# The same steps in another order on all five engines of a transformer block in exact fp32 parts

## The chip, the cores and the metric

The kernel runs on 8 cores of one Trainium2 chip, one launch, each core on one of the 8 sequences of the batch. Nothing is exchanged between the cores. The metric is the device time of the slowest core in microseconds (us). The engines are TensorE (PE in the profile; its weight loads are PEld), VectorE (DVE), ScalarE (ACT), GpSimd (POOL) and SyncE (SP, which here only issues DMAs).

## The reference

Per sequence (T = 1024 tokens, D = 256), with layernorm without weights in front of each part:

```python
x = x + 0.5 * ffn(layernorm(x))
x = x + attn(layernorm(x))
x = x + 0.5 * ffn(layernorm(x))
# ffn: token shift, xr = mu_r*x + (1-mu_r)*x_prev, xk likewise
#   sigmoid(xr @ W_r.T) * (relu(xk @ W_k.T)**2 @ W_v.T)
# attn: 8 heads of 64, phi(u) = elu(u) + 1, q = phi(x@W_Q.T), k = phi(x@W_K.T), v = x@W_V.T
#   S = gamma*S + k v^T;  z = gamma*z + k;  out = (q S) / (q.z + eps)   (one step per token)
#   (out * sigmoid(x @ W_g.T + b)) @ W_O.T
```

## The kernel before

Tokens are worked on in 4 groups of 256 tokens for the projections and the two ffn parts, and in 8 chunks of 128 for the attention. A step's name carries its number: in the first ffn `ffn_k:0` to `ffn_k:3` are groups 0 to 3, in the second `ffn_k:4` to `ffn_k:7`; `q:i`, `k:i`, `g:i` (queries, keys, gate) are half a group's features each; `v:c`, `scores:c`, `numer:c`, `state:c`, `project:c` belong to chunk c. A letter a or b is one half of a step.

Nearly all products are made in three passes (`three_passes`): each operand is split into a high part, rounded to fp32r, and a low part, the difference to it; the product is high x high, high x low weight, low x high weight. ScalarE makes the high parts (`w_high`, `mix_r_high`, `square_high`, `y_high`, `x_high`), VectorE or GpSimd the low parts (`w_low`, `mix_k_low`, `mix_r_low`, `square_low`, `y_low`, `x_low`) with one subtraction each. A low part is needed only in the third pass. The first two groups of ffn_k and ffn_v are multiplied directly in fp32 (L1016, L1031).

The attention is in chunks: `scores:c` multiplies keys and queries of the chunk, per head of 64 features, as 64x64 pieces (L1087); VectorE's `masked:c` multiplies with the decay mask; `numer:c` adds the S part, queries times state as 64x64 pieces (L1109, from chunk 1 on), and the at part, masked scores times values as 128x64 pieces (L1116); `outputs:c` on VectorE divides; `state:c` makes the chunk's share of the new state as 128x64 pieces (L1129), and `s_add:c` adds it. Then `y_flip` and a DMA (`y_move`), or `y_turn` on TensorE for the last two chunks, turn the result, `gated` multiplies with the gate, and `project:c` with `b_residual:c` adds it to X.

The ffn part: `stats` and `moments` (VectorE), `rstd` (GpSimd), `norm` (ScalarE or VectorE), `turn` (TensorE, L990), `turned`, `prev_k` and `prev_r` (ScalarE, token shift), `mix_k` and `mix_r` (VectorE, L788), `ffn_k`, `relu`, `square`, `ffn_v`, with `ffn_r` and `ffn_gate` beside, then `ffn_out` and `residual`. `warm` are products of zeros whose result nobody reads (L978).

The order of every engine is written out by hand in five strings (PE_ORDER, ACT_ORDER, DVE_ORDER, POOL_ORDER, SP_ORDER), and each engine works through its string strictly; semaphores hold a step until its operands are there and its targets are free. All results of TensorE but scores and numer go to a ring of four PSUM banks: the bank of a step is its place in PE_ORDER (scores, numer and warm left out) modulo four, so each step also waits until the step four places before it was read by its last reader (`emptied`, `last_reader`; for example `mix_r` for a turn, `fgate` for ffn_r, `b_residual` for project). A new PE_ORDER is therefore a new assignment of banks too.

## Time and profile before

| | |
|---|---|
| median of 3 runs | 144.03 us (143.61 to 144.1) |
| span of the profiled execution, slowest core (4) | 141.9 us |
| spans of the 8 cores | 140.4 to 141.9 us |
| busy on the slowest core: PE, PEld, DVE, ACT, POOL | 132.7, 124.1, 117.6, 90.9, 56.6 us |
| DMA moved | 10.25 MB, mean 72 GB/s |

The time counts from launch to end, the span from the first to the last instruction of a core; the span of the profiled execution is 2.1 us under the median of the times. Busy time of an engine is the union of its instructions, so overlapping ones count once. In the rows of TensorE a number behind x is a count of instructions; an fp32 product of the source is two of them. Where a row ends in square brackets, the engine stood idle that long before it, and behind the arrow is what released it.

### The profile page before, as it was taken

The numbers are of one execution on the slowest core, as the hardware profiler recorded it, in microseconds if no ns is written. First come the engines' busy times: TensorE is split into PE (matmuls) and PEld (weight loads), VectorE is DVE, ScalarE is ACT, GpSimd is POOL, SyncE is SP. The second block draws the span as 40 slices with busy tenths as digits, with TensorE's granted clock in tenths as the row PEclk, the third lists the DMA queues.
The fourth block names the chain that finished last, engine by engine and source line by source line (L and its number), as shares of the span: only waits on it lengthen the run. The fifth ranks groups of instructions, "written<-read, shape, count | busy, mean of one in ns | idle before, by whom it ended". The sixth has DMA issues, their size and how long they took to land. (4 is left out here: it accounts for less than half of the span.)

```text
span 141.9 us, 4369 instructions; the slowest of 8 cores (140.4 to 141.9 us)
## 1 busy us (share of the span) xinstructions
PE 132.7 (94%) x1636; PEld 124.1 (87%) x1636; DVE 117.6 (83%) x259; ACT 90.9 (64%) x181; POOL 56.6 (40%) x89
## 2 busy tenths in 40 slices
PE   7994996999999999999999999999999989999990
PEld 7974994999979998898989898998999889999990
DVE  1878697779978999958999887599996999869882
ACT  3188999999994566055755117080699626999840
POOL 4253077892030229704405001076614375254221
PEclk9997799999999999999999999999999999999999
DMA  4699800000036000241740343203062100000224
GB/s 129 210 291 332 291 9 7 0 0 0 5 74 140 13 0 2 44 109 35 172 101 0 79 97 89 42 5 71 10 140 64 25 0 5 0 0 5 76 74 148
DMA packets 10677, 10.25 MB, mean 72 GB/s; under 512 B 1312, under 2 KB 9248, under 8 KB 10656
## 3 DMA queue, kind: packets, MB, share of 16 engines
q1 hardware_dynamic: 10368, 9.84, 26.1%
q8 instruction: 13, 0.21, 0.7%
q10 hardware_dynamic: 288, 0.14, 0.5%
q14 instruction: 8, 0.07, 0.2%
HBM read 4.47 MB, written 1.05 MB: 39 GB/s over the span
## 5 line engine op out<-in xcount | busy, mean ns | idle before, releaser
L680 ACT ACTIVATE yh<-yg 128x512 fp32r<-128x512 f32 (+1 forms) x9 | 5.2, 583 | 16.4 <-DVE yg L921 15.5
L451 POOL TENSOR_TENSOR yl<-yg,yh 128x512 fp32r<-128x512 f32 (+1 forms) x6 | 6.8, 1128 | 16.0 <-ACT yh L680 13.9
L741 DVE BATCH_NORM_STATS2 bn<-X 128x6 f32<-128x256 f32 x24 | 9.1, 415 | 2.2 <-DMA X<-x 2.0
L861 DVE TENSOR_TENSOR at<-ps_qk,dmask 128x512 f32<-128x512 f32 x16 | 10.2, 678 | 0.0
L490 POOL TENSOR_TENSOR rs<-ve,m_half 128x2 f32<-128x2 f32 x12 | 8.3, 696 | 3.7 <-DVE ve L751 3.0
L419 POOL TENSOR_TENSOR ksl<-ksq,ksh 128x512 fp32r<-128x512 f32 (+1 forms) x4 | 4.6, 1152 | 12.2 <-ACT ksh L619 9.8
L788 DVE SCALAR_TENSOR_TENSOR mix_k<-ring,small_sb,mix_k 128x256 f32<-128x256 f32 x16 | 7.0, 477 | 2.7 <-issue 1.3
L1116 PE MATMUL ps_num<-vv,at 128*64 128x65 f32 x256 | 9.2, 224 | 0.0
L488 POOL TENSOR_TENSOR ve<-mv,ln_eps 128x2 f32<-128x2 f32 x10 | 3.2, 316 | 14.9 <-DVE mv L747 14.8
L849 DVE STREAM_TRANSPOSE raw_<-phi_k 128x512 f32<-128x512 f32 x8 | 8.9, 1110 | 0.0
L1087 PE MATMUL ps_qk<-phi_q,phi_k 64*64 64x128 f32 (+1 forms) x256 | 8.8, 255 | 0.0
L1087 PEld LDWEIGHTS ps_qk<-phi_q,phi_k 64*64 64x64 f32 x256 | 6.8, 132 | 2.2 <-issue 2.0
L429 POOL TENSOR_TENSOR X<-X,fout 128x512 f32<-128x512 f32 (+1 forms) x5 | 6.5, 1307 | 5.1 <-issue 3.3
L1116 PEld LDWEIGHTS ps_num<-vv,at 128*64 128x64 f32 x256 | 8.1, 137 | 0.5
L788 DVE SCALAR_TENSOR_TENSOR mix_r<-ring,small_sb,mix_r 128x256 f32<-128x256 f32 x16 | 7.1, 475 | 1.3 <-issue 1.2
L978 PE MATMUL ps_num<-blank 128*128 128x128 f32 x40 | 7.1, 354 | 1.1 <-DVE blank L695 1.1
L978 PEld LDWEIGHTS ps_num<-blank 128*128 128x128 f32 x40 | 6.8, 267 | 1.1 <-DVE blank L695 1.1
L990 PE MATMUL ring<-ident,xn_f 128*128 128x128 f32 x32 | 5.5, 299 | 2.3 <-ACT xn_f L532 2.1
L501 POOL TENSOR_TENSOR Sd<-S,power 128x260 f32<-128x260 f32 x6 | 3.8, 629 | 9.5 <-DVE S L874 9.5
L410 POOL TENSOR_TENSOR mixl_r<-mix_r,mixh_r 128x512 fp32r<-128x512 f32 x3 | 4.6, 1536 | 7.4 <-ACT mixh_r L593 5.2
L463 POOL TENSOR_TENSOR kd<-kt,dmask 128x512 f32<-128x512 f32 x4 | 4.3, 1063 | 7.9 <-DMA kt<-raw_ 7.9
L646 ACT ACTIVATE ex_k<-ring 128x512 f32<-128x512 f32 x8 | 4.8, 598 | 4.1 <-PE ring L954 3.7
(151 smaller groups left out, 445.5 us busy)
## 6 DMA issues: line engine op xcount, KB each, us to landing
kt<-raw_ SPq DMA_DIRECT2D x16, 128.0 KB, 2.7
yt<-raw_ SPq DMA_DIRECT2D x24, 64.0 KB, 2.2
out<-X SPq DMA_DIRECT2D x8, 128.0 KB, 2.1
X<-x SPq DMA_DIRECT2D x3, 256.0 KB, 7.2
xn_f<-xn_f SPq DMA_DIRECT2D x12, 64.0 KB, 2.1
phi_k<-w_k SPq DMA_DIRECT2D x1, 512.0 KB, 8.1
phi_q<-w_q SPq DMA_DIRECT2D x1, 512.0 KB, 9.0
qd<-w_v SPq DMA_DIRECT2D x1, 512.0 KB, 9.7
```

The source lines that it names most:

```text
L429: eng.tensor_tensor(X[:, chunks, :], X[:, chunks, :], fout[j % 2][:, z, :], ALU.add).then_inc(s_res, worth(half))
L451: eng.tensor_tensor(in_blocks(yl[c % 2], half), yg[:, :, cols_of(half)].rearrange("p n (d t) -> p n d t", t=ROWS), in_blocks(yh[c % 2], ha ...
L490: pool.tensor_tensor(rs[:, at_, :], ve[:, at_, :], m_half[:, :], ALU.pow).then_inc(s_rstd[key], 1)
L680: act.activation(in_blocks(yh[c % 2], half), yg[:, :, cols_of(half)].rearrange("p n (d t) -> p n d t", t=ROWS), ACT.Copy).then_inc(s_yh, w ...
L741: last = dve.bn_stats(bn[:, at_, z, :], X[:, Z * g + z, :])
L788: last = dve.scalar_tensor_tensor(mix[m][j % 2][:, k, :], tile("turn", j)[:, k * GT:(k + 1) * GT], mu[:, k:k + 1], mix[m][j % 2][:, k, :], ...
L849: dve.transpose(kf.rearrange("p (m d c) -> p m d c", m=BLOCKS, d=PT * Z)[:, :, 2 * h * Z:(2 * h + 2) * Z, :], qk["k"][g % 2][:, 2 * h:2 * ...
L861: last = dve.tensor_tensor(at[:, :, e, :], ps_qk[e][:, :, :], dmask[:, :, e, :], ALU.mult)
L978: pe.matmul(ps_num[:, 0, 0:P], blank[:, :], blank[:, :], start=True, stop=True)
L990: last = pe.transpose(tile(step, n)[:, out_at(z, k)], xn[:, z, k * P:(k + 1) * P], ident[:, :])
L1087: last = pe.matmul(ps_qk[e][some, d, HALF * f:P], qk["k"][par][rows, d, tokens][:, some], qk["q"][par][rows, d, tokens][:, HALF * f:P], st ...
L1116: last = pe.matmul(num(d, e)[some, :], at[:, d, e, some], vv[c % 4][:, 2 * d + e, :], start=c == 0, stop=c == 0 or d == PT - 1)
```

## The change

Only the five strings differ. No step is added or taken away; on TensorE (104 entries), ScalarE (149) and SyncE (13) each string holds the same entries in another order, and between VectorE and GpSimd 21 entries go from VectorE to GpSimd and 16 the other way, so VectorE has 178 in place of 183 and GpSimd 54 in place of 49. To GpSimd go k_decay 2 to 4, q_decay:4, mix_k_low 3, 5, 6, 7a, mix_r_low 0, 3, 5, 6, 7a, 7b, residual 0a and 6, w_low fv, k, v, and x_low 1 and 2. To VectorE go k_decay:1, q_decay 0, 6, 7, mix_k_low:7b, mix_r_low:2, residual 0b, 1, 4, 7a, square_low 3, 4, w_low fk, fr, and y_low 3 and 7b.

```diff
 PE_ORDER = """
-warm:12 turn:0 warm:8 ffn_k:0a ffn_k:0b turn:1 ffn_r:0 ffn_v:0a turn:2 ffn_v:0b ffn_k:1 ffn_r:1 ffn_v:1 b_turn:0
-ffn_r:2 turn:3 q:0 k:0 q:1 g:0 g:1 ffn_k:2 k:1 ffn_r:3 ffn_k:3 v:0 scores:0 ffn_v:2 k:2 q:2 k:3 q:3 g:2 state:0
-numer:0 scores:1 v:1 ffn_v:3 g:3 v:2 scores:2 numer:1 state:1 v:3 k:4 q:4 k:5 q:5 v:4 scores:3 numer:2 state:2 g:4
-project:0 v:5 scores:4 numer:3 state:3 q:6 k:6 v:6 scores:5 numer:4 state:4 project:1 k:7 q:7 g:5 project:2 project:3
-scores:6 numer:5 state:5 turn:4 g:6 g:7 turn:5 scores:7 numer:6 state:6 v:7 project:4 numer:7 y_turn:6 project:5
-y_turn:7 ffn_r:4 ffn_k:4 project:6 turn:6 project:7 ffn_k:5 ffn_r:5 ffn_v:4 turn:7 ffn_k:6 ffn_v:5 ffn_r:6 ffn_k:7a
+warm:12 warm:8 turn:0 ffn_k:0a ffn_k:0b turn:1 ffn_v:0a ffn_r:0 ffn_v:0b turn:2 ffn_k:1 ffn_r:1 ffn_v:1 b_turn:0
+ffn_r:2 turn:3 k:0 q:0 g:0 g:1 ffn_k:2 q:1 k:1 ffn_r:3 ffn_k:3 ffn_v:2 k:2 q:2 g:2 ffn_v:3 k:3 q:3 scores:0 v:0 v:1
+scores:1 numer:0 state:0 v:2 v:3 scores:2 numer:1 state:1 q:4 k:4 q:5 g:3 k:5 numer:2 state:2 scores:3 v:4 v:5
+scores:4 state:3 numer:3 k:6 project:0 q:6 project:1 q:7 numer:4 state:4 scores:5 k:7 g:4 g:5 state:5 numer:5 scores:6
+project:2 g:6 turn:4 project:3 v:6 v:7 numer:6 scores:7 state:6 turn:5 g:7 y_turn:6 numer:7 project:4 project:5
+ffn_k:4 y_turn:7 ffn_r:4 project:6 turn:6 project:7 ffn_k:5 ffn_r:5 ffn_v:4 turn:7 ffn_k:6 ffn_v:5 ffn_r:6 ffn_k:7a
 ffn_k:7b ffn_v:6 ffn_r:7 ffn_v:7a ffn_v:7b
 """
 ACT_ORDER = """
-decays:0 rests:0 prev_k:0 w_high:fr turned:0 prev_r:0 w_high:fv relu:0a relu:0b norm:1 mix_r_high:0 square:0b
-turned:1 prev_k:1 prev_r:1 ffn_gate:0 w_high:q mix_r_high:1 turned:2 prev_k:2 w_high:k prev_r:2 relu:1 square:1
-mix_r_high:2 b_norm:0 ffn_gate:1 w_high:g w_high:fk x_high:0 ffn_gate:2 turned:3 prev_k:3 q_neg:0 prev_r:3 q_exp:0
-mix_k_high:2 k_neg:0 k_exp:0 q_neg:1 q_exp:1 mix_r_high:3 w_high:v gates:0 mix_k_high:3 relu:2 gates:1 square:2
-k_neg:1 w_high:o ffn_gate:3 k_exp:1 square_high:2 relu:3 square:3 square_high:3 values:0 x_high:1 k_neg:2 k_exp:2
-q_neg:2 q_exp:2 q_neg:3 k_neg:3 k_exp:3 q_exp:3 b_norm:2 gates:2 values:1 x_high:2 values:2 gates:3 values:3 k_neg:4
-b_norm:3 k_exp:4 q_neg:4 y_high:0 q_exp:4 k_neg:5 q_neg:5 k_exp:5 q_exp:5 values:4 y_high:1 gates:4 x_high:3 values:5
-y_high:2 k_neg:6 q_neg:6 k_exp:6 values:6 q_exp:6 y_high:3 k_neg:7 k_exp:7 q_neg:7 q_exp:7 norm:4 gates:5 y_high:4
-turned:4 prev_k:4 norm:5 prev_r:4 turned:5 gates:6 prev_k:5 gates:7 mix_k_high:4 mix_r_high:4 prev_r:5 values:7
-y_high:5 mix_k_high:5 y_high:6 mix_r_high:5 y_high:7a ffn_gate:4 y_high:7b relu:4 square:4 turned:6 prev_k:6
-square_high:4 prev_r:6 relu:5 square:5 mix_k_high:6 mix_r_high:6 square_high:5 ffn_gate:5 turned:7 prev_k:7 prev_r:7
-relu:6 mix_k_high:7a mix_k_high:7b square:6 mix_r_high:7a mix_r_high:7b square_high:6 ffn_gate:6 relu:7a relu:7b
-square_high:7a square_high:7b ffn_gate:7
+rests:0 decays:0 prev_k:0 w_high:fk w_high:fr turned:0 w_high:fv prev_r:0 relu:0a relu:0b norm:1 mix_r_high:0
+square:0b turned:1 prev_k:1 prev_r:1 ffn_gate:0 w_high:k mix_r_high:1 turned:2 prev_k:2 relu:1 prev_r:2 square:1
+ffn_gate:1 b_norm:0 mix_r_high:2 w_high:q x_high:0 w_high:g turned:3 ffn_gate:2 prev_k:3 prev_r:3 k_neg:0 k_exp:0
+q_neg:0 mix_k_high:2 q_exp:0 gates:0 mix_r_high:3 mix_k_high:3 gates:1 relu:2 q_neg:1 square:2 q_exp:1 square_high:2
+k_neg:1 k_exp:1 x_high:1 ffn_gate:3 relu:3 square:3 w_high:v k_neg:2 square_high:3 w_high:o k_exp:2 q_neg:2 q_exp:2
+gates:2 k_neg:3 b_norm:2 k_exp:3 q_neg:3 q_exp:3 values:0 values:1 values:2 x_high:2 values:3 q_neg:4 q_exp:4 k_neg:4
+q_neg:5 b_norm:3 k_exp:4 q_exp:5 y_high:0 k_neg:5 gates:3 k_exp:5 values:4 values:5 x_high:3 y_high:1 k_neg:6 k_exp:6
+q_neg:6 q_exp:6 y_high:2 q_neg:7 q_exp:7 y_high:3 k_neg:7 k_exp:7 gates:4 gates:5 norm:4 gates:6 turned:4 y_high:4
+prev_k:4 values:6 prev_r:4 norm:5 values:7 mix_r_high:4 mix_k_high:4 turned:5 prev_k:5 y_high:5 prev_r:5 gates:7
+mix_k_high:5 mix_r_high:5 y_high:6 relu:4 y_high:7a y_high:7b square:4 square_high:4 ffn_gate:4 turned:6 prev_k:6
+prev_r:6 mix_k_high:6 relu:5 square:5 ffn_gate:5 mix_r_high:6 square_high:5 turned:7 prev_k:7 prev_r:7 mix_k_high:7a
+relu:6 mix_k_high:7b square:6 square_high:6 mix_r_high:7a mix_r_high:7b relu:7a ffn_gate:6 relu:7b square_high:7a
+square_high:7b ffn_gate:7
 """
 DVE_ORDER = """
-stats:0a stats:0b moments:0 gammas:0 norm:0a norm:0b mask:0 mix_k:0a mix_k:0b stats:1 moments:1 mix_r:0a stats:2
-mix_r:0b moments:2 square:0a mix_r_low:0 norm:2 mix_k:1 mix_r:1 ffn_out:0a residual:0a stats:3 b_stats:0a ffn_out:0b
-moments:3 mix_k:2 b_stats:0b b_moments:0 mix_r:2 norm:3 w_low:k ffn_out:1 w_low:q first_low:0 mix_k:3 mix_r:3 q_phi:0
-b_stats:1 mix_k_low:2 b_moments:1 k_phi:0 q_phi:1 k_flip:0 w_low:fv b_norm:1 mix_r_low:3 mix_k_low:3 b_flip:1 w_low:v
-k_phi:1 k_flip:1 w_low:o x_low:1 mask:1 ffn_out:2 masked:0 powers:0 k_phi:2 q_phi:2 residual:2 b_stats:2 b_moments:2
-k_phi:3 k_flip:2 s_add:0 q_phi:3 masked:1 b_flip:2 q_decay:1 ffn_out:3 outputs:0 y_flip:0 b_stats:3 outputs:1
-b_moments:3 x_low:2 k_flip:3 y_flip:1 gated:0 s_add:1 q_decay:3 masked:2 k_phi:4 b_flip:3 q_phi:4 k_flip:4 k_decay:2
-q_phi:5 k_phi:5 q_decay:4 gated:1 outputs:2 s_add:2 y_flip:2 masked:3 x_low:3 k_flip:5 k_decay:3 b_residual:0
-outputs:3 gated:2 q_decay:5 masked:4 y_flip:3 k_decay:4 s_add:3 q_phi:6 y_low:2 k_phi:6 gated:3 masked:5 s_add:4
-outputs:4 y_flip:4 b_residual:1 k_phi:7 stats:4 q_phi:7 moments:4 k_flip:6 b_residual:2 b_residual:3 stats:5 k_flip:7
-moments:5 gated:4 s_add:5 masked:6 outputs:5 y_low:4 mix_k:4 y_flip:5 mix_r:4 outputs:6 s_add:6 masked:7 gated:5
-mix_k:5 mix_r:5 b_residual:4 outputs:7 gated:6 b_residual:5 stats:6 moments:6 y_low:6 gated:7a gated:7b norm:6
-b_residual:6 mix_r_low:5 stats:7a mix_k_low:5 b_residual:7 mix_k:6 stats:7b mix_r:6 moments:7 norm:7a norm:7b
-mix_k_low:6 mix_r_low:6 ffn_out:4 square_low:5 mix_k:7a mix_k:7b mix_r:7a mix_k_low:7a mix_r:7b mix_r_low:7a
-ffn_out:5 square_low:6 residual:5 square:7a mix_r_low:7b square:7b ffn_out:6 square_low:7b residual:6 ffn_out:7a
-ffn_out:7b residual:7b
+stats:0a stats:0b moments:0 norm:0a norm:0b mix_k:0a mix_k:0b stats:1 moments:1 gammas:0 stats:2 moments:2 mix_r:0a
+mix_r:0b square:0a mask:0 w_low:fr norm:2 mix_k:1 mix_r:1 ffn_out:0a ffn_out:0b stats:3 residual:0b b_stats:0a
+b_stats:0b b_moments:0 moments:3 mix_k:2 w_low:fk mix_r:2 norm:3 mix_r_low:2 ffn_out:1 first_low:0 w_low:q residual:1
+mix_k:3 mix_r:3 b_stats:1 k_phi:0 b_moments:1 mix_k_low:2 q_phi:0 b_norm:1 b_flip:1 k_flip:0 powers:0 q_phi:1
+q_decay:0 k_phi:1 mask:1 ffn_out:2 residual:2 k_flip:1 square_low:3 q_decay:1 k_phi:2 b_stats:2 q_phi:2 b_moments:2
+w_low:o ffn_out:3 k_flip:2 masked:0 q_phi:3 k_phi:3 b_flip:2 k_flip:3 masked:1 s_add:0 outputs:0 y_flip:0 k_decay:1
+masked:2 q_decay:3 b_stats:3 s_add:1 b_moments:3 outputs:1 q_phi:4 gated:0 b_flip:3 k_phi:4 y_flip:1 q_phi:5 outputs:2
+s_add:2 masked:3 k_phi:5 k_flip:4 y_flip:2 x_low:3 gated:1 k_flip:5 s_add:3 masked:4 q_decay:5 k_phi:6 b_residual:0
+gated:2 outputs:3 q_phi:6 y_flip:3 k_flip:6 b_residual:1 q_phi:7 stats:4 y_low:2 outputs:4 gated:3 y_flip:4 s_add:4
+moments:4 masked:5 k_phi:7 q_decay:6 y_low:3 s_add:5 q_decay:7 masked:6 gated:4 b_residual:2 k_flip:7 outputs:5
+b_residual:3 stats:5 moments:5 y_low:4 y_flip:5 mix_k:4 mix_r:4 outputs:6 masked:7 s_add:6 gated:5 mix_k:5 mix_r:5
+gated:6 outputs:7 b_residual:4 b_residual:5 stats:6 y_low:6 moments:6 gated:7a gated:7b norm:6 b_residual:6 y_low:7b
+stats:7a square_low:4 b_residual:7 mix_k:6 stats:7b moments:7 mix_r:6 norm:7a norm:7b ffn_out:4 residual:4
+square_low:5 mix_k:7a mix_k:7b mix_r:7a mix_r:7b mix_k_low:7b ffn_out:5 square_low:6 square:7a residual:5 square:7b
+ffn_out:6 square_low:7b ffn_out:7a residual:7a ffn_out:7b residual:7b
 """
 POOL_ORDER = """
-rstd:0 w_low:fr rstd:1 rstd:2 mix_r_low:1 residual:0b rstd:3 b_rstd:0 mix_r_low:2 residual:1 w_low:g w_low:fk
-b_rstd:1 square_low:2 k_decay:0 b_rstd:2 square_low:3 k_decay:1 q_decay:0 s_decay:1 q_decay:2 residual:3 b_rstd:3
-y_low:0 s_decay:2 y_low:1 s_decay:3 s_decay:4 y_low:3 q_decay:6 s_decay:5 k_decay:5 rstd:4 q_decay:7 rstd:5 k_decay:6
-s_decay:6 mix_r_low:4 y_low:5 mix_k_low:4 rstd:6 y_low:7a y_low:7b square_low:4 rstd:7 residual:4 mix_k_low:7b
-square_low:7a residual:7a
+rstd:0 rstd:1 rstd:2 mix_r_low:0 residual:0a mix_r_low:1 b_rstd:0 rstd:3 w_low:k w_low:g b_rstd:1 mix_r_low:3
+mix_k_low:3 w_low:fv square_low:2 x_low:1 w_low:v b_rstd:2 q_decay:2 k_decay:0 s_decay:1 residual:3 x_low:2 s_decay:2
+b_rstd:3 k_decay:2 k_decay:3 q_decay:4 s_decay:3 y_low:0 s_decay:4 y_low:1 k_decay:4 k_decay:5 s_decay:5 rstd:4 rstd:5
+k_decay:6 s_decay:6 mix_r_low:4 mix_k_low:4 y_low:5 rstd:6 y_low:7a mix_k_low:5 mix_r_low:5 rstd:7 mix_k_low:6
+mix_r_low:6 mix_k_low:7a mix_r_low:7a mix_r_low:7b square_low:7a residual:6
 """
 
 SP_ORDER = """
-b_move:1 k_move:0 b_move:2 y_move:0 k_move:1 y_move:1 b_move:3 y_move:2 k_move:2 y_move:3 y_move:4 k_move:3 y_move:5
+b_move:1 k_move:0 b_move:2 k_move:1 y_move:0 b_move:3 y_move:1 y_move:2 k_move:2 y_move:3 y_move:4 k_move:3 y_move:5
 """
```

## Rows read from the trace of the kernel before

**Rows 1.** The page: span, engine shares, and TensorE's granted clock in 40 slices.

```profile
span 141.9 us, 4369 instructions; the slowest of 8 cores (140.4 to 141.9 us)
...
PE 132.7 (94%) x1636; PEld 124.1 (87%) x1636; DVE 117.6 (83%) x259; ACT 90.9 (64%) x181; POOL 56.6 (40%) x89
...
PEclk9997799999999999999999999999999999999999
```

**Rows 2.** TensorE in order of time, core 4, start: start us, us, instructions.

```profile
1.05 5.12 PE L978 MATMUL ps_num<-blank 128*128 128x128 f32 x24 [1.05 <-DVE blank L695]
...
6.27 0.67 PE L990 MATMUL ring<-ident,xn_f 128*128 128x128 f32 x4
...
6.77 1.95 PE L978 MATMUL ps_num<-blank 128*128 128x128 f32 x16
...
8.56 1.89 PE L1016 MATMUL ring<-mix_k,raw_ 128*128 128x256 f32 x8
...
12.56 1.09 PE L990 MATMUL ring<-ident,xn_f 128*128 128x128 f32 x4 [2.11 <-ACT xn_f L532]
...
22.74 1.96 PE L1031 MATMUL ring<-raw_,ksq 128*128 128x256 f32 x8 [1.30 <-ACT ksq L612]
```

**Rows 3.** TensorE in order of time, core 6, the start.

```profile
12.38 0.63 PE L990 MATMUL ring<-ident,xn_f 128*128 128x128 f32 x4 [2.10 <-ACT xn_f L532]
...
21.91 1.96 PE L1031 MATMUL ring<-raw_,ksq 128*128 128x256 f32 x8 [1.15 <-ACT ksq L612]
```

**Rows 4.** ScalarE in order of time, core 4, the start.

```profile
6.97 0.84 ACT L585 ACTIVATE mix_k<-ring,rest 128x255 f32<-128x255 f32 x2 [1.88 <-PE ring L990]
...
11.33 1.09 ACT L532 ACTIVATE xn_f<-X,nm,rs 128x256 f32<-128x256 f32 x2
...
16.66 1.05 ACT L526 ACTIVATE wh_q<-phi_q 128x1024 fp32r<-128x1024 f32 x1
...
21.31 0.58 ACT L603 ACTIVATE ksq<-ring 128x512 f32<-128x512 f32 x1
```

**Rows 5.** TensorE in order of time, core 4: parted and paired attention steps.

```profile
41.28 1.10 PE L1087 MATMUL ps_qk<-phi_q,phi_k 64*64 64x128 f32 x32
...
42.30 0.74 PE L954 MATMUL ring<-wh_fv,ksh 128*128 128x256 f32 x4
...
79.43 0.97 PE L1087 MATMUL ps_qk<-phi_q,phi_k 64*64 64x128 f32 x29
...
80.92 1.15 PE L1116 MATMUL ps_num<-vv,at 128*64 128x65 f32 x32
...
112.25 0.70 PE L1109 MATMUL ps_num<-S,qd 64*64 64x65 f32 x32
...
112.87 1.15 PE L1116 MATMUL ps_num<-vv,at 128*64 128x65 f32 x32
```

**Rows 6.** TensorE in order of time, core 4: the four waits behind 27 us.

```profile
67.55 0.74 PE L954 MATMUL ring<-xth,wh_k 128*128 128x256 f32 x4 [0.22 <-DVE S L874]
...
96.11 0.74 PE L954 MATMUL ring<-wh_o,yh 128*128 128x256 f32 x4 [0.30 <-DVE X L926]
...
114.43 0.63 PE L1137 MATMUL ring<-ident,y 128*128 128x128 f32 x4 [0.41 <-DVE mix_r L788]
...
126.74 0.64 PE L954 MATMUL ring<-wh_fv,ksl 128*128 128x256 f32 x4
127.47 0.67 PE L990 MATMUL ring<-ident,xn_f 128*128 128x128 f32 x4
```

**Rows 7.** VectorE in order of time, core 4, the end.

```profile
138.98 0.43 DVE L429 TENSOR_TENSOR X<-X,fout 128x256 f32<-128x256 f32 x1 [0.19 <-POOL X L429]
```

**Rows 8.** Groups of instructions by line and shape: low parts on VectorE and GpSimd.

```profile
L410 POOL TENSOR_TENSOR mixl_r<-mix_r,mixh_r 128x512 fp32r<-128x512 f32 x3 | 4.6, 1536 | 7.4 <-ACT mixh_r L593 5.2 <-issue 2.2
...
L410 DVE TENSOR_TENSOR mixl_r<-mix_r,mixh_r 128x512 fp32r<-128x512 f32 x4 | 2.7, 686 | 0.6 <-ACT mixh_r L593 0.6
```

**Rows 9.** TensorE in order of time, core 1, the late stage.

```profile
114.54 0.63 PE L1137 MATMUL ring<-ident,y 128*128 128x128 f32 x4 [1.10 <-DVE mix_r L788]
```

## The prediction

> **What bounds the kernel now.** I read the page first: its engine shares and the line of TensorE's granted clock. TensorE is busy 132.7 us of a span of 141.9 us on the slowest core [rows 1], so an order can win only TensorE's idle time, the price of TensorE changing from one form of matmul to another, and what lies before its first and behind its last product. Then I read TensorE's instructions in order of time. In the first 23 us it is not yet fed: warm-up products, the first turn at 6.27, ffn_k:0 at 8.56, a wait of 2.11 us ahead of turn:1 at 12.56, and ffn_v:1 at 22.74 [rows 2]. From some 27 us to 138 us it works with four waits worth the name: 0.22, 0.30 and 0.41 us, and 0.26 us at 127.47, where 0.73 us lie between two starts in place of the 0.47 us of other groups [rows 6]. Third, the chain of work that ended last runs over TensorE in its late part, through the ring of four PSUM banks, and ends in two adds [rows 7]. The times of the runs (144.03 us median) are 2.1 us above this span. I take that as fixed and make the sum on the span.
>
> **Part 1, the start: warm:8 moves ahead of turn:0.** Before, 24 instructions (warm:12) run from 1.05, turn:0 comes at 6.27 and 16 more (warm:8) take 6.77 to 8.56 = 1.79 us behind it [rows 2]. Now all 40 come first, so turn:0 is about 1.6 us later, 7.9 us. What follows hangs on ScalarE: prev_k:0 came 0.70 us behind turn:0 (6.97), norm:1 at 11.33, relu:1 at 21.31 [rows 4]. Before norm:1 the new order adds only w_high:fk, half a us that fits where ScalarE waited (for DVE's mix_k:0) before; so norm:1, and turn:1 with it, come 1.6 us later, 14.2 us. Between norm:1 and square:1, which releases ffn_v:1, ScalarE loses w_high:q (1.05 us [rows 4], some 0.95 from start to start), while w_high:k and prev_r:2 stay. TensorE meanwhile has ffn_v:0a ahead of ffn_r:0. The new ring also makes turn:2 wait for mix_r:1 and ffn_k:1 for ffn_out:0a, both about 18.3 to 18.7 us by my walk, against a relu:1 that ScalarE reaches near 20.7 us anyway. So 1.6 - 0.95 = 0.65 us stays, less what short waits of ScalarE absorb: 0 at best. The granted clock adds to that. After the wait of 2.11 us the slowest core, core 4, was granted the lower clock for a while, 7 tenths on average in two of the slices [rows 1], and its turn:1 took 1.09 us where that of core 6 took 0.63 us [rows 2, 3]; from turn:1 to ffn_v:1 core 4 took 22.74 - 12.56 = 10.18 us, core 6 took 21.91 - 12.38 = 9.53 us [rows 2, 3]: 0.65 us. The new start has that wait again and a second one of some 1.5 us between turn:0 and ffn_k:0, where warm:8 stood. The slowest core of eight counts, and it may be one of these. I take +0.6 us, bounds 0 and +1.6 (all of the delay, nothing recovered).
>
> **Part 2, the four waits.** 67.55 was k:5 behind s_add:1 on a PSUM bank; 96.11 was project:2 behind b_residual:1; 114.43 was y_turn:6 on the bank of turn:5, which mix_r:5 had to read first; 127.47 was turn:7 behind norm:7, which waited for GpSimd's rstd:7 [rows 6]. In the new order k:5 stands on the bank of q:4 (long read); project:2 on that of k:7 and after numer:5; y_turn:6 comes behind g:7 on the bank of v:7, which ScalarE reads early, and outputs:6 has a projection's time to end; moments:7 stands ahead of mix_r:6, so norm:7 is ready earlier. The four sum to 1.19 us, with the slots around them (group starts 0.1 us wider than work alone) about 1.3 us. I take -1.3, bounds -1.3 and 0 (each comes back somewhere).
>
> **Part 3, TensorE's attention steps.** The words of the change say side by side more often. I counted: steps of scores, numer and state that stand next to another of the three are 14 neighbours before and 14 after, in nine groups both times. What differs is the sequence of forms. Scores and the S part of numer are 64*64, the at part of numer and state 128*64, all else 128*128. Before, six of eight scores stand directly ahead of such an S part; after, one (scores:2). Changes of form along the whole order: 26 before, 34 after. The price: scores alone take 41.28 to 42.30 = 1.02 us, an S part alone 112.25 to 112.87 = 0.62 us, sum 1.64; as a pair 79.43 to 80.92 = 1.49 [rows 5], so parting costs 0.15 us, and up to 0.2 more if full products come between (the first product behind a form change starts some 0.1 us late on either side). That makes 0.17 us a change at most. No row shows scores next to state, or an at part ahead of an S part of the same length; it could be nothing. I take 0.11 us, nearer the pair since five such pairs are parted: 8 x 0.11 = +0.9 us, bounds 0 and +1.4.
> The Trainium skill, page TensorEngine Tiling (Array Packing), section Key Properties, says that a change of tiling mode, not just of tile, drains TensorE. This speaks against the change as it stands. The trace agrees in kind, with the 0.15 us above; by that rule part 3 would stand at its upper bound, rival E.
>
> **Part 4, low parts and residuals exchanged.** VectorE gives up 21 steps and takes 16; GpSimd the other way round. On VectorE a low part of a mix costs 0.69 us, on GpSimd 1.54 us on average [rows 8]. VectorE was the second engine, GpSimd idle most of the time [rows 1], so the net is a lighter VectorE and some 8 us more on GpSimd. All of it lies beside TensorE, as long as each low part arrives before the third of the three passes of its product, about 1 us after the first. I walked every product with the durations above: the tightest are xtl for k:2 (1 us spare), mix_k_low:6 (1.5 us), square_low:7a (0.7 us). And one bank: ffn_v:4 stands on the bank of turn:6 and waits for mix_r:6, which has moments:7 and stats:7b in front of it; before it just fitted, now it misses by about 0.1 us. I take +0.1, bounds 0 and +1.1 (the longest single wait of that stage, on core 1: 1.10 us [rows 9]).
>
> **Part 5, the end.** Before, GpSimd's residual:7a keeps VectorE's residual:7b waiting for 0.19 us, until 138.98 [rows 7]. Now both are on VectorE, and residual:6 is on GpSimd, done by then. -0.2 us, bounds -0.2 and 0. The last store is the same.
>
> **The sum.** 141.9 + 0.6 - 1.3 + 0.9 + 0.1 - 0.2 = 142.0 us of span, so 144.1 us as the runs count. All lower bounds together give -1.5, all upper ones +4.1 us; that all fall on one side is unlikely, and 8 in 10 I put at 142.6 to 145.5: from A below to just above B and C.
>
> **The rivals.** (A) The changes of form cost nothing and the start only half: 144.1 - 0.9 - 0.3 = 142.9 us. For it: TensorE's steps of the same length may hide each other's fill, and the start on a full-clock core walks out even. Against: the pair row. (B) The other side: the start passes in full. Place: turn:0 behind 20 warm-ups; price 1.6 us in place of 0.6: 145.1 us. It decides from the point where ffn_k:1 ends later than ScalarE reaches relu:1, thus if mix_r:1 or ffn_out:0a comes over 0.4 us later than walked, which a low clock in ffn_v:0a and ffn_r:0 does. (C) New waits from slower low parts on GpSimd or from banks, one of 1.1 us in place of the 0.1, as in [rows 9]: 145.1 us. (D) The change doesn't move the waits, only their places (part 2 at 0, part 3 at half): 144.1 + 1.3 - 0.5 = 144.9 us, for it that every engine's steps are the same in number and kind. (E) Each of the 8 further changes of form costs its upper price, 8 x 0.17 = 1.4 in place of 0.9: 144.6 us.
>
> **Chances.** My forecast 0.35; A 0.26; B 0.14; C 0.10; D 0.07; E 0.08. The measurement can tell about 0.5% (0.7 us) from no change, so faster means under 143.3, slower over 144.7. A is faster (0.26), and 0.05 of the forecast; B, C and D are slower but for 0.04 of them (0.27), as is 0.02 of the forecast and 0.02 of E. Faster 0.31, same 0.38, slower 0.31.
>
> **What would show it.** Right on the start: turn:0 near 7.9, turn:1 near 14.2, ffn_v:1 near 23.3 us and a low clock on some cores. On the waits: no idle over 0.2 us ahead of k:5, project:2, y_turn:6 and turn:7. On the forms: a triple with an inner change of form longer than the 3.0 us that scores, numer and state took together. On the end: residual:7b directly behind ffn_out:7b. The prediction is wrong if ffn_v:1 comes at the old time, if parted scores take no longer, or if TensorE shows a new wait over 0.5 us between 27 and 138 us.

## The result, and the profile after

The changed kernel takes 153.96 us (median of 4 runs, 153.53 to 154.41), the kernel before 144.06 us on the same chip (143.61 to 144.2). The ratio is 1.0677, with a 95% interval of 1.064 to 1.0713: slower by 9.9 us, where 144.1 us was forecast and 145.5 us was the upper end of the range.

The page of the changed kernel, against [rows 1]: span, busy time, TensorE's granted clock. The slowest core is core 5. Line numbers are one lower than before.

```profile
span 152.2 us, 4369 instructions; the slowest of 8 cores (149.8 to 152.2 us)
...
PE 135.6 (89%) x1636; PEld 124.8 (82%) x1636; DVE 127.1 (84%) x254; ACT 91.3 (60%) x181; POOL 66.1 (43%) x94
...
PEclk9999999999999969999999999999999999999999
```

TensorE's busy time grew by 2.9 us, so most of the 10.3 us of span are waits. The line to look at is VectorE's: it has 5 instructions fewer than before (254 for 259) and is busy 9.5 us longer. The groups of instructions by line and shape show one cause. First the kernel before, then the changed one, VectorE's layernorm:

```profile
L756 DVE TENSOR_SCALAR xn_f<-X,mv,rs 128x256 f32<-128x256 f32 x10 | 4.1, 450 | 1.6 <-POOL rs L490 1.5
```

```profile
L755 DVE TENSOR_SCALAR xn_f<-X,mv,rs 128x256 f32<-128x256 f32 x10 | 8.8, 923 | 2.1 <-POOL rs L489 2.1
```

The same ten instructions take 923 ns each in place of 450. TensorE in order of time, against [rows 2, 6]:

```profile
8.09 0.60 PE L989 MATMUL ring<-ident,xn_f 128*128 128x128 f32 x4
...
14.23 0.63 PE L989 MATMUL ring<-ident,xn_f 128*128 128x128 f32 x4 [2.03 <-ACT xn_f L531]
...
16.75 0.74 PE L953 MATMUL ring<-wl_fr,mixh_r 128*128 128x256 f32 x4 [0.56 <-DVE wl_fr L388]
...
23.51 1.97 PE L1030 MATMUL ring<-raw_,ksq 128*128 128x256 f32 x8 [0.72 <-ACT ksq L611]
...
27.71 0.74 PE L953 MATMUL ring<-wh_fr,mixl_r 128*128 128x256 f32 x4 [0.76 <-DVE mixl_r L409]
...
31.61 0.73 PE L953 MATMUL ring<-xth,wl_q 128*128 128x256 f32 x4 [0.81 <-DVE wl_q L388]
...
43.95 0.74 PE L953 MATMUL ring<-wh_fv,ksh 128*128 128x256 f32 x4 [1.24 <-DVE phi_q L834]
...
52.06 0.73 PE L953 MATMUL ring<-wh_fv,ksl 128*128 128x256 f32 x4 [1.19 <-DVE ksl L418]
53.26 0.75 PE L953 MATMUL ring<-xth,wh_k 128*128 128x256 f32 x4 [0.47 <-DVE phi_k L834]
...
129.97 0.63 PE L989 MATMUL ring<-ident,xn_f 128*128 128x128 f32 x4 [1.16 <-DVE xn_f L755]
...
137.81 0.44 PE L989 MATMUL ring<-ident,xn_f 128*128 128x128 f32 x2 [0.91 <-DVE xn_f L755]
```

The lines at 8.09, 14.23 and 23.51 are the start and stand about where they were forecast; the wait of 0.56 us between them was not forecast. The seven waits behind 24 us sum to 6.54 us, each is on VectorE, and only the one of turn:7 had one in its place before, of 0.26 us [rows 6]. All eight cores show these seven waits, 6.2 to 6.6 us in sum. Behind the one at 53.26 the granted clock is at its lower level, 1.2 GHz, for most of the stretch from 54 to 58 us (0.57 of full speed on average): groups of product that elsewhere start 0.47 us apart are up to 0.85 us apart, some 1.6 us in all.

Why VectorE is late shows when its order of time is laid beside GpSimd's. VectorE of the changed kernel:

```profile
14.99 1.71 DVE L388 TENSOR_TENSOR wl_fr<-raw_,wh_fr 128x512 fp32r<-128x512 f32 x1
...
24.36 2.69 DVE L755 TENSOR_SCALAR xn_f<-X,mv,rs 128x256 f32<-128x256 f32 x2 [0.33 <-POOL rs L489]
26.98 0.68 DVE L409 TENSOR_TENSOR mixl_r<-mix_r,mixh_r 128x512 fp32r<-128x512 f32 x1
...
28.78 2.77 DVE L388 TENSOR_TENSOR wl_q<-phi_q,wh_q 128x1024 fp32r<-128x1024 f32 x1
...
40.91 2.40 DVE L719 TENSOR_TENSOR_SCAN power<-gammas,S 128x128 f32<-128x128 f32 x4
43.23 0.66 DVE L834 SCALAR_TENSOR_TENSOR phi_q<-ring,ex_q 128x512 f32<-128x512 f32 x1
...
48.02 2.40 DVE L428 TENSOR_TENSOR X<-X,fout 128x512 f32<-128x512 f32 x1
50.34 1.09 DVE L848 STREAM_TRANSPOSE raw_<-phi_k 128x512 f32<-128x512 f32 x1
51.36 0.65 DVE L418 TENSOR_TENSOR ksl<-ksq,ksh 128x512 fp32r<-128x512 f32 x1
...
135.08 2.68 DVE L755 TENSOR_SCALAR xn_f<-X,mv,rs 128x256 f32<-128x256 f32 x2 [0.42 <-POOL rs L489]
```

GpSimd of the same core:

```profile
24.19 2.39 POOL L388 TENSOR_TENSOR wl_k<-phi_k,wh_k 128x1024 fp32r<-128x1024 f32 x1
28.07 2.39 POOL L388 TENSOR_TENSOR wl_g<-gate,wh_g 128x1024 fp32r<-128x1024 f32 x1 [1.49 <-ACT wh_g L525]
...
40.78 1.30 POOL L418 TENSOR_TENSOR ksl<-ksq,ksh 128x512 fp32r<-128x512 f32 x1 [0.40 <-ACT ksh L618]
...
47.45 2.42 POOL L388 TENSOR_TENSOR wl_v<-qd,wh_v 128x1024 fp32r<-128x1024 f32 x1 [1.34 <-ACT wh_v L525]
...
134.91 1.29 POOL L409 TENSOR_TENSOR mixl_k<-mix_k,mixh_k 128x512 fp32r<-128x512 f32 x1
136.34 1.27 POOL L409 TENSOR_TENSOR mixl_r<-mix_r,mixh_r 128x512 fp32r<-128x512 f32 x1
```

Each long line of VectorE from 24 us on starts a little behind a subtraction of GpSimd and ends with it, plus its own length. (The two norms are two instructions each; the second of norm:7 falls behind the second subtraction.) residual:2 is an add of the form that takes 0.68 us at 31.47; begun at 48.02 beside wl_v (47.45 to 49.87), it ends at 50.42. wl_q took 1.22 us before, and w_low:fr, begun at 14.99 beside GpSimd's mix_r_low:0 (14.74 to 16.15), takes 1.71 us where a low part of its size takes 0.69 us [rows 8]. Each then hands its delay to TensorE: w_low:fr to the wait at 16.75, norm:3 to mixl_r and the wait at 27.71, wl_q to the one at 31.61, the scans of power to phi_q and 43.95, residual:2 to ksl and 52.06, norm:6 and norm:7 to 129.97 and 137.81.

I call the excess of a VectorE instruction over what the same instruction usually takes its stretching, and sum those over 0.2 us on the slowest core: 1.8 us before, 15.7 us after. Some 0.8 us of it in every kernel is outputs:6 and outputs:7, which write another layout and are simply longer. The sums leave out half steps for which the kernel before shows no usual length: y_low:7b, 0.75 us too long in the change, and y_low:7b and square_low:7b, together 2.1 us too long in the run e2 below.

The kernel before had such meetings too, in the other order. Its VectorE, then its GpSimd:

```profile
22.93 1.22 DVE L389 TENSOR_TENSOR wl_k<-phi_k,wh_k 128x1024 fp32r<-128x1024 f32 x1
...
25.60 1.22 DVE L389 TENSOR_TENSOR wl_q<-phi_q,wh_q 128x1024 fp32r<-128x1024 f32 x1
```

```profile
23.25 2.03 POOL L410 TENSOR_TENSOR mixl_r<-mix_r,mixh_r 128x512 fp32r<-128x512 f32 x1 [0.51 <-issue]
25.82 2.15 POOL L429 TENSOR_TENSOR X<-X,fout 128x512 f32<-128x512 f32 x1 [0.54 <-issue]
```

There VectorE began first, and it was GpSimd's step of 1.3 us that took 2.03 and 2.15 us, for which TensorE did not wait. The mean of 1536 ns in [rows 8] is three steps, of which the one of 2.03 us is the long one: the trace of before held the effect, as an average.

### The profile page after: what moved, and what is told of

Read it like the earlier page. It is cut to its first block and busy times, and to the rows that moved or that the text cites. A ratio compares the mean times of both kernels' runs of the same rounds, so it can differ in the third digit from the quotient of the medians.

```text
span 152.2 us, 4369 instructions; the slowest of 8 cores (149.8 to 152.2 us)
## 1 busy us (share of the span) xinstructions
PE 135.6 (89%) x1636; PEld 124.8 (82%) x1636; DVE 127.1 (84%) x254; ACT 91.3 (60%) x181; POOL 66.1 (43%) x94
## 5 line engine op out<-in xcount | busy, mean ns | idle before, releaser
L409 POOL TENSOR_TENSOR mixl_r<-mix_r,mixh_r 128x512 fp32r<-128x512 f32 (+1 forms) x8 | 10.1, 1261 | 3.7 <-ACT mixh_r L592 2.5
L462 POOL TENSOR_TENSOR kd<-kt,dmask 128x512 f32<-128x512 f32 x6 | 6.9, 1150 | 9.0 <-PE ring L1128 4.9
L755 DVE TENSOR_SCALAR xn_f<-X,mv,rs 128x256 f32<-128x256 f32 x10 | 8.8, 923 | 2.1 <-POOL rs L489 2.1
L673 ACT ACTIVATE vv<-ring 128x512 f32<-128x512 f32 x8 | 4.8, 595 | 9.5 <-PE ring L953 9.5
L645 ACT ACTIVATE ex_q<-ring 128x512 f32<-128x512 f32 x8 | 4.8, 595 | 8.2 <-PE ring L953 8.2
L662 ACT ACTIVATE gate<-ring,half_b 128x256 f32<-128x256 f32 x16 | 6.5, 469 | 3.5 <-PE ring L953 3.5
L989 PEld LDWEIGHTS ring<-ident,xn_f 128*128 128x128 f32 x32 | 3.5, 141 | 5.7 <-issue 4.0
```

The source lines that it names most:

```text
L409: eng.tensor_tensor(mixl[m][j % 2][:, k, :], mix[m][j % 2][:, k, :], mixh[m][j % 2][:, k, :].bitcast(F32), ALU.subtract).then_inc(s_mixl[m ...
L645: act.activation(ex[m][:, :, :], tile(m, i)[:, :].rearrange("p (d t) -> p d t", d=2), ACT.Relu, scale=-1.0).then_inc(s_neg[m], 1)
L755: last = dve.tensor_scalar(columns_of(xn, key, g, z), rows_of(g, z), mv[:, at_, z, 0:1], rs[:, at_, z:z + 1], ALU.subtract, ALU.mult)
L989: last = pe.transpose(tile(step, n)[:, out_at(z, k)], xn[:, z, k * P:(k + 1) * P], ident[:, :])
```

## The experiments

Theory H: a VectorE instruction with its operands in SBUF is held until the GpSimd subtraction beside it ends, and the exchange of low parts brought such meetings onto the path. Rival O: the new order itself (banks, forms, lateness of steps) costs the time. Rival L: GpSimd's low parts are simply slow and late. The runs were made on different chips, on which the kernel before took 144.06 to 144.95 us, so they are compared by their ratios to it; a per cent is 1.44 us.

| run | time us | ratio to the kernel before, 95% | stretching us |
|---|---|---|---|
| the change | 153.96 | 1.0677 (1.064 to 1.0713) | 15.7 |
| e1 assignment back | 151.3 | 1.0444 (1.0401 to 1.0487) | 11.4 |
| e2 exchange alone | 155.85 | 1.077 (1.0703 to 1.0838) | 11.8 |
| e3 GpSimd only writes | 144.81 | 0.9994 (0.9968 to 1.002) | 4.3 |
| e4 pairs | 155.1 | 1.0715 (1.0644 to 1.0786) | 15.3 |
| e6 before, only writes | 144.64 | 0.9979 (0.9946 to 1.0012) | 1.4 |
| e7 e3 and pairs | 145.81 | 1.0067 (1.0035 to 1.0098) | 3.8 |
| e8 e3 and warm-up back | 143.98 | 0.9937 (0.9907 to 0.9967) | 4.5 |
| e9 pieces | 147.89 | 1.0215 (1.0165 to 1.0265) | 10.1 |
| e10 weights only write | 149.18 | 1.0294 (1.0265 to 1.0323) | 10.8 |
| e11 before, pieces | 144.7 | 0.9994 (0.9962 to 1.0025) | 1.9 |
| e13 e2, only writes | 150.48 | 1.0424 (1.0339 to 1.0508) | 4.2 |
| e14 e9 and warm-up back | 146.86 | 1.017 (1.0125 to 1.0215) | 10.9 |

**e1, the assignment of before in the new orders.** The 37 exchanged steps go back to the engine they had before, each placed by the time at which it started in the changed kernel.

```diff
 DVE_ORDER = """
-mix_r:0b square:0a mask:0 w_low:fr norm:2 mix_k:1 mix_r:1 ffn_out:0a ffn_out:0b stats:3 residual:0b b_stats:0a
+mix_r:0b square:0a mask:0 mix_r_low:0 norm:2 mix_k:1 mix_r:1 ffn_out:0a ffn_out:0b residual:0a stats:3 b_stats:0a
...
 POOL_ORDER = """
-rstd:0 rstd:1 rstd:2 mix_r_low:0 residual:0a mix_r_low:1 b_rstd:0 rstd:3 w_low:k w_low:g b_rstd:1 mix_r_low:3
+rstd:0 rstd:1 rstd:2 w_low:fr residual:0b mix_r_low:1 b_rstd:0 w_low:fk rstd:3 mix_r_low:2 w_low:g residual:1 b_rstd:1
```

> The changed kernel's TensorE, ScalarE and SyncE orders as they are; only the exchange between VectorE and GpSimd is taken back: the 21 steps that had gone to GpSimd are on VectorE again and the 16 others on GpSimd, each at the place in the other string that answers to its start in the trace of the changed kernel. Theory H (a VectorE instruction that reads two SBUF operands, or a norm, is held until the GpSimd instruction that runs beside it ends; the changed kernel shows 15.7 us of such stretching, the kernel before 1.8 us): stretching falls below 4 us and the time to 145 to 148 us. Rival O (the new order of TensorE, its PSUM banks and the new start cost the 10 us): stays at 152 to 154 us.

151.3 us, by ratios 2.3% less than the change. This is above H's range of 145 to 148 us and below O's of 152 to 154, so the run decides for neither by its time. H's expectation that stretching falls below 4 us missed: VectorE is still stretched by 11.4 us, now in other places (w_low:q beside w_low:g, residual:2 beside square_low:3, mix_k_low:5 beside square_low:4). Taking the assignment back in the new orders does not take the meetings back; how much of this run's loss they are was not tried.

**e2, the exchange alone in the orders of before.** The mirror image of e1, with the same kind of edit.

```diff
 DVE_ORDER = """
-moments:3 mix_k:2 b_stats:0b b_moments:0 mix_r:2 norm:3 w_low:k ffn_out:1 w_low:q first_low:0 mix_k:3 mix_r:3 q_phi:0
+residual:0b mix_k:2 b_stats:0b b_moments:0 mix_r:2 norm:3 mix_r_low:2 ffn_out:1 w_low:q residual:1 first_low:0 mix_k:3
...
 POOL_ORDER = """
-rstd:0 w_low:fr rstd:1 rstd:2 mix_r_low:1 residual:0b rstd:3 b_rstd:0 mix_r_low:2 residual:1 w_low:g w_low:fk
+rstd:0 rstd:1 rstd:2 mix_r_low:0 residual:0a mix_r_low:1 rstd:3 b_rstd:0 w_low:k w_low:g b_rstd:1 w_low:fv mix_r_low:3
```

> The kernel before with all its orders; only the exchange is made: the same 21 steps on GpSimd and 16 on VectorE, each at the place that answers to its start in the trace of before. Theory H: norms and low parts of VectorE meet GpSimd's reads at new places, some 5 to 10 us of stretching, time 147 to 152 us. Rival O: 143.5 to 145 us, as TensorE's order is the old one.

155.85 us: none of the new TensorE order is in it, and it is as slow as the whole change, which speaks against O. But it is above H's range with less stretching than the change, so more is in it. (With the half steps that the table leaves out it is 13.9 us, for 16.4 in the change.) Part is the clock: its TensorE waits 1.73 us for a held wl_q (3.05 us), and the page shows the lower clock behind it, in the ninth and tenth slice of 3.85 us. The 5 in the fifth slice stands behind the wait of 2.6 us ahead of turn:1, like the low slices of before in [rows 1]. First line TensorE in order of time on core 2, second the page:

```profile
30.96 0.74 PE L953 MATMUL ring<-xth,wl_q 128*128 128x256 f32 x4 [1.73 <-DVE wl_q L388]
```

```profile
PEclk9999599968999999999999999999999999999996
```

e13 below looks at the rest.

**e3, GpSimd's low parts only write.** In the changed kernel each low part on GpSimd becomes two writes of zeros of the same size; the third pass of those products multiplies zeros. Orders, semaphores and lengths stay about as they were (a 128x1024 low part took 2.39 us, its two writes 2.0), but GpSimd reads nothing in them.

```diff
+        def zeros(eng, t, sem, by):
+            eng.memset(t.bitcast(F32), 0.0).then_inc(s_zero, 1)
+            zeroed[0] += 1
+            eng.wait_ge(s_zero, zeroed[0])
+            eng.memset(t.bitcast(F32), 0.0).then_inc(sem, by)
...
         def w_low(eng, n):
             eng.wait_ge(s_wh[n], 1)
+            if eng is nc.gpsimd:
+                return zeros(eng, wl[n][:, :, :], s_wl[n], 1)
...
```

> The changed kernel, in which every low part that GpSimd makes is set to zero by two memsets of the same size (so it leaves out the third, small product term of these operands) in place of the subtraction that reads two SBUF operands. GpSimd's steps stay about as long (some 1.1 us for 128x512). Theory H: VectorE is no longer held by them (only k_decay, q_decay, state decay and residual on GpSimd still read), stretching under 3 us, time 145 to 148 us. Rival L (low parts come late because GpSimd is slow): 152 to 154 us, nothing changes. Rival O: 152 to 154 us.

144.81 us, ratio 0.9994: the whole loss is gone with every order unchanged. That is just below H's range of 145 to 148 us, with more stretching left (4.3 us) than the 3 us expected. VectorE on its slowest core, core 4, then that core's TensorE:

```profile
27.65 1.21 DVE L398 TENSOR_TENSOR wl_q<-phi_q,wh_q 128x1024 fp32r<-128x1024 f32 x1
```

```profile
122.00 0.63 PE L1007 MATMUL ring<-ident,xn_f 128*128 128x128 f32 x4 [0.37 <-DVE xn_f L773]
```

wl_q takes 1.21 us again, and the second line is TensorE's only wait over 0.2 us behind 24 us, 0.37 us for norm:6. O is refuted for the change, since every order is unchanged. L is nearly so: the writes are a little shorter (by 0.2 to 0.4 us a low part), and on the changed kernel's slowest core no wait of TensorE over 0.2 us is on a result of GpSimd. The run that keeps the subtractions, e9 below, speaks against L without this reserve. As a control, e6 does the same to the kernel before.

> The kernel before with the same replacement as in the run before (each low part that GpSimd makes is two memsets of the same size, so it leaves those low parts' product out). This is the old order without holds. Theory H: it had 1.0 us of holds only, one of them (norm:6) ahead of a turn: 143.4 to 144.3 us. With the new order's 144.8 us it tells what the order alone is worth.

144.64 us, 0.9979. The time is above the expected 143.4 to 144.3 us, on a chip where the kernel before took 144.79: the replacement by itself gives nothing that can be told from no change, so what e3 won back is the meetings.

**e5 and e12, the hold by itself.** Two kernels of their own: six kinds of VectorE instruction beside a GpSimd instruction, data in place for both. In e5 VectorE's instruction is queued without a wait of its own:

```diff
+                dve.memset(tick[:, :], 0.0).then_inc(s_dve, 1)
+                dve.memset(pad[:, :], 0.0).then_inc(s_v, 1)
...
+                    dve.tensor_tensor(t[:, :], a[:, 0:512], b[:, 0:512], ALU.subtract).then_inc(s_v, 1)
```

> A kernel of its own, outputs zero (it computes nothing of the reference): VectorE starts one instruction of six kinds (scale: the norm's tensor_scalar 128x256 from SBUF; both: 128x512 from two SBUF operands; psum: 128x512 from PSUM and SBUF; turn: transpose 128x512; stats: 128x256; scan: 128x128 from two SBUF operands) about 0.3 us after GpSimd has started nothing (idle), a subtraction 128x1024 from two SBUF operands (reads2, 2.4 us) or two memsets (sets), three times each. Then GpSimd starts a subtraction 128x512 while VectorE runs nothing, a 128x1024 subtraction, a 128x1024 scale, or 128x512 from PSUM. Theory H: scale, both and scan take 1.5 us or more longer beside reads2 and end with GpSimd's instruction; psum, turn and stats take their usual time; scale may be held by sets too, both is not. In the other direction GpSimd's subtraction is some 1 us longer beside the VectorE subtraction and not beside psum. Rival O: no kind differs by more than 0.1 us between idle and reads2.

VectorE's two-operand instructions were not held at all. GpSimd was, though it had started 0.38 us earlier; both engines in order of time, core 1:

```profile
36.16 3.20 POOL L55 TENSOR_TENSOR p<-p 128x1024 f32<-128x1024 f32 x1 [0.21 <-DVE tick L83]
36.54 0.63 DVE L89 TENSOR_TENSOR both_reads<-a,b 128x512 f32<-128x512 f32 x1
```

The same GpSimd step takes 2.34 us beside a transposition, statistics or a PSUM operand, and 3.20 us here: 0.86 us for an instruction of 0.63. (Beside a scan it takes 2.87, beside layernorm's form 2.80 us.) The other half of the run agrees with H: a GpSimd subtraction of 512 columns takes 1.26 us alone and beside a PSUM operand, and 2.14 us beside a VectorE subtraction of 1024. Layernorm's form was held in e5, by a write (0.70 us in place of 0.23), but not by the subtraction. So H as expected missed here for the instructions that matter. The guess left was that it depends on who comes second. e12 puts VectorE surely second: GpSimd gives the semaphore ahead of its long step, and VectorE's instruction waits for that and for a short step of its own.

```diff
+                pool.memset(tiny[:, :], 0.0).then_inc(s_go, 1)
...
+                    pool.tensor_tensor(p3[:, 0:n], p1[:, 0:n], p2[:, 0:n], ALU.subtract).then_inc(s_pool, 1)
...
+                dve.wait_ge(s_go, i + 1)
+                dve.memset(pad[:, :], 0.0).then_inc(s_v, 1)
+                dve.wait_ge(s_v, 2 * i + 1)
```

> A kernel of its own that only measures holds: VectorE's instruction is issued behind a semaphore that GpSimd gives ahead of its own long instruction, and behind a short step of its own, so it surely comes second. GpSimd's instruction is a subtraction of 256, 512 or 1024 columns, a write of 1024, or nothing. The outputs are zeros. Theory H: two-operand instructions of VectorE with both in SBUF (0.63 us alone) and scans last until GpSimd's subtraction ends, so about 0.6, 1.2 and 2.3 us less the head start of 0.2 to 0.4 us, plus their own 0.63; they stay 0.63 beside a write. The one with an operand in PSUM, the transposition and the statistics stay as alone everywhere. The norm's form (a tensor and two scalars from SBUF, 0.23 us) is held by both the subtraction and the write. If all of VectorE's instructions stay as alone, the hold needs something else that the block's trace has, and H's mechanism is open.

Both engines in order of time, core 5:

```profile
62.59 2.34 POOL L54 TENSOR_TENSOR p<-p 128x1024 f32<-128x1024 f32 x1
...
62.92 2.55 DVE L80 TENSOR_TENSOR both_reads<-a,b 128x512 f32<-128x512 f32 x1
...
68.99 2.34 POOL L54 TENSOR_TENSOR p<-p 128x1024 f32<-128x1024 f32 x1
...
69.32 0.69 DVE L82 TENSOR_TENSOR psum_reads<-ps,b 128x512 f32<-128x512 f32 x1
...
90.34 0.95 POOL L56 MEMSET p<- 128x1024 f32 x1
...
90.70 0.74 DVE L78 TENSOR_SCALAR scale_sets<-a,c 128x256 f32<-128x256 f32 x1
...
93.11 0.95 POOL L56 MEMSET p<- 128x1024 f32 x1
...
93.47 0.69 DVE L80 TENSOR_TENSOR both_sets<-a,b 128x512 f32<-128x512 f32 x1
```

All of them, from the same view, us of VectorE's instruction:

| VectorE's instruction | GpSimd idle | subtracts 256 columns | 512 | 1024 | writes 1024 |
|---|---|---|---|---|---|
| two SBUF operands | 0.69 | 0.94 | 1.48 | 2.55 | 0.69 |
| layernorm's form | 0.41 | 0.54, 0.61 | 1.07 | 2.16 | 0.74 |
| scan, both operands SBUF | 0.42 | 0.67 | 1.21 | 2.29 | 0.42 |
| one operand in PSUM | 0.69 | 0.69 | 0.69 | 0.69 | 0.69 |
| transposition | 0.71 | 0.71 | 0.71 | 0.71 | 0.71 |
| statistics | 0.43 | 0.43 | 0.43 | 0.43 | 0.43 |

H holds in each cell behind a GpSimd step that is under way: no rate is shared, a held VectorE instruction ends 0.1 to 0.6 us behind GpSimd's, however long that is. Layernorm's form is held by a pure write too, which explains most of the stretching left in e3.

**e4 and e7, scores back ahead of numer.** For chunks 3 to 7 the scores stand directly ahead of the S part again, 26 changes of form in place of 34; e4 in the changed kernel, e7 in e3.

```diff
-scores:1 numer:0 state:0 v:2 v:3 scores:2 numer:1 state:1 q:4 k:4 q:5 g:3 k:5 numer:2 state:2 scores:3 v:4 v:5
-scores:4 state:3 numer:3 k:6 project:0 q:6 project:1 q:7 numer:4 state:4 scores:5 k:7 g:4 g:5 state:5 numer:5 scores:6
-project:2 g:6 turn:4 project:3 v:6 v:7 numer:6 scores:7 state:6 turn:5 g:7 y_turn:6 numer:7 project:4 project:5
+scores:1 numer:0 state:0 v:2 v:3 scores:2 numer:1 state:1 q:4 k:4 q:5 g:3 k:5 scores:3 numer:2 state:2 v:4 v:5
+scores:4 numer:3 state:3 k:6 project:0 q:6 project:1 q:7 scores:5 numer:4 state:4 k:7 g:4 g:5 scores:6 numer:5 state:5
+project:2 g:6 turn:4 project:3 v:6 v:7 scores:7 numer:6 state:6 turn:5 g:7 y_turn:6 numer:7 project:4 project:5
```

> The changed kernel with scores put directly ahead of numer again for chunks 3 to 7 (bank order untouched): changes of matmul form fall from 34 to 26. The timeline of the changed kernel gives 3.20 to 3.36 us for the triples with an inner change against 3.04 us, in sum 1.3 us. If TensorE's own time counts there: 152.4 to 153.2 us. If those stretches wait for other engines anyway: 153.5 to 154.2 us.

> The new order with GpSimd's low parts as memsets (that product left out) and scores directly ahead of numer in chunks 3 to 7: 26 changes of form in place of 34. TensorE has no wait between 27 and 120 us there, so its own time must show: 1.3 us less than the same kernel without it, 143.5 us. If changes of form cost nothing of themselves: 144.8 us.

Neither is faster; e7 is 1.0 us slower than e3. Yet the groups became shorter. TensorE of the changed kernel, chunk 2 (77.70 to 80.91, 3.21 us) and chunk 3 (83.91 to 87.26, 3.35 us), start of the group and of what follows:

```profile
77.70 0.70 PE L1108 MATMUL ps_num<-S,qd 64*64 64x65 f32 x32
...
80.91 0.74 PE L953 MATMUL ring<-wh_v,xth 128*128 128x512 f32 x2
...
83.91 1.10 PE L1086 MATMUL ps_qk<-phi_q,phi_k 64*64 64x128 f32 x32
...
87.26 0.74 PE L953 MATMUL ring<-xth,wh_k 128*128 128x256 f32 x4
```

The five such groups take 3.21, 3.35, 3.20, 3.36 and 3.35 us, where the paired ones of before took 3.04 [rows 5]. In e7, core 0, four of the five take 3.04 again and one 3.18, but one of them waits first (so on all eight cores, 0.87 to 2.09 us):

```profile
96.81 0.95 PE L1104 MATMUL ps_qk<-phi_q,phi_k 64*64 64x128 f32 x29 [1.96 <-DVE phi_k L852]
...
99.85 0.39 PE L971 MATMUL ring<-wh_o,yh 128*128 128x256 f32 x1
```

These are the scores of chunk 6, put ahead of numer:5. They need k_phi:7, and VectorE's order has that late, behind outputs:4 and masked:5. Most cores show smaller new waits too, on core 0 of 0.29 us at 113.4 and 0.61 us at 117.4. The new order paid 1.3 us in changes of form and got for it that no scores wait; undoing it alone saves 1.1 us of form changes and brings waits of 1.9 to 3.3 us in sum on the eight cores of e7. Both expectations missed this: at worst they had no change.

**e8, the warm-up back,** in e3.

```diff
-warm:12 warm:8 turn:0 ffn_k:0a ffn_k:0b turn:1 ffn_v:0a ffn_r:0 ffn_v:0b turn:2 ffn_k:1 ffn_r:1 ffn_v:1 b_turn:0
+warm:12 turn:0 warm:8 ffn_k:0a ffn_k:0b turn:1 ffn_v:0a ffn_r:0 ffn_v:0b turn:2 ffn_k:1 ffn_r:1 ffn_v:1 b_turn:0
```

> The new order with GpSimd's low parts as memsets (that product left out) and the 8 warm-up products back behind turn:0. Prediction of part 1: turn:0 at 6.3 us in place of 8, ffn_v:1 0.6 us earlier (ScalarE's steps set it), 144.2 us. If the delay passes in full: 143.2 us. If it is absorbed: 144.8 us.

143.98 us in place of 144.81: the start cost 0.8 us, by ratios too.

**e9, GpSimd's steps in pieces.** The changed kernel, full arithmetic and all orders kept; each low part and residual on GpSimd is issued in pieces of at most 256 columns.

```diff
-            eng.tensor_tensor(mixl[m][j % 2][:, k, :], mix[m][j % 2][:, k, :], mixh[m][j % 2][:, k, :].bitcast(F32),
-                              ALU.subtract).then_inc(s_mixl[m], worth(half))
+            for i in halves(eng, k):
+                eng.tensor_tensor(mixl[m][j % 2][:, i, :], mix[m][j % 2][:, i, :], mixh[m][j % 2][:, i, :].bitcast(F32),
+                                  ALU.subtract).then_inc(*((s_mixl[m], worth(half)) if i.stop == k.stop else (s_piece, 1)))
```

> The changed kernel with the same orders and the same arithmetic; only GpSimd's low parts and residual additions are cut into separate instructions of at most 256 columns each (a 128x1024 low part becomes four, a 128x512 one two). Theory H (a VectorE instruction that reads two operands from SBUF is held until the GpSimd instruction beside it ends): a hold is then at most about 0.74 us, the length of a 256-column piece, instead of up to 2.4 us; the 15.7 us by which VectorE's instructions are longer than usual fall to 6 to 9 us, and the time from 154.0 to 148 to 151 us. Rival G (VectorE gets in only when GpSimd has nothing queued, or both share a rate): the stretching stays at about 15 us, each added piece costs GpSimd some 0.2 us, and the time is 154 to 156 us.

147.89 us: by ratios 4.6 of the 6.8%, 6.7 us, come back by cutting GpSimd's instructions, though GpSimd is busy longer than in the change (74.3 us for 66.1). VectorE and TensorE on core 0:

```profile
28.66 1.42 DVE L411 TENSOR_TENSOR wl_q<-phi_q,wh_q 128x1024 fp32r<-128x1024 f32 x1
```

```profile
27.59 0.73 PE L983 MATMUL ring<-wh_fr,mixl_r 128*128 128x256 f32 x4 [0.44 <-DVE mixl_r L434]
```

wl_q takes 1.42 us in place of 2.77, the wait at 27.6 is 0.44 in place of 0.76. VectorE gets in between two pieces, so G falls, and so does L, since GpSimd spends more time on its low parts here. The stretching fell less than forecast (10.1 us): there are now many short holds, which the slack absorbs.

**e10, only the weights' low parts write,** the edit of e3 in w_low alone.

```diff
         def w_low(eng, n):
             eng.wait_ge(s_wh[n], 1)
+            if eng is nc.gpsimd:
+                return zeros(eng, wl[n][:, :, :], s_wl[n], 1)
```

> The changed kernel, with the low parts of the weights k, g, fv and v on GpSimd replaced by two writes of zeros of the same size (those products' third terms are zero); all other low parts on GpSimd stay as they are. It prices a part of the holds: those beside the weights' low parts are 5.3 us of the 15.7 (norm:3 1.97, w_low:q 1.57, residual:2 1.72). If every hold costs the same share of itself (9.1 us of time for 13.9 us of added holds), the time falls by 3.5 us to 150.5. If those near the start cost more, because TensorE waits there (7 us of waits between 27 and 54 us), it falls by 5 us or more, to 149 or less. If what counts is the end (norm:6 and norm:7, 2 us of waits behind 129 us), it falls by less than 2 us, to over 152.

149.18 us: by ratios 3.8%, 5.5 us, come back for 4.9 us less stretching, where all holds together give 6.8%, 9.8 us, for 11.4 us (from the change to e3). That fits the expectation for holds early in the kernel, between 24 and 53 us: they cost their full length and a little more, the low clock behind them perhaps included.

**e11, pieces in the kernel before,** the edit of e9.

> The kernel before, with GpSimd's low parts and residuals cut into instructions of at most 256 columns, as a version that might beat it. Its stretching is 1.8 us, of which little lies ahead of a wait of TensorE. Theory H: between 143.5 and 144.9 us, a ratio of 0.995 to 1.003. Rival G, or a cost of the added instructions on GpSimd: over 145 us.

144.7 us, 0.9994: nothing to win and no cost of the pieces can be told.

**e13, e2 with writes in place of GpSimd's low parts,** the edit of e3 in e2.

> The kernel before with the exchange of low parts and residuals alone (the orders of the run with the exchange alone, which took 155.9 us), and GpSimd's low parts replaced by two writes of zeros of the same size. Theory H (the exchange costs only by the holds on VectorE and what follows from them, the low clock at the start included): 144.5 to 146.5 us. Rival O (the exchange placed this way is also late in itself, because GpSimd reaches its steps late or its order makes VectorE's steps late): 148 us or more, since the lateness stays when the operands are gone.

150.48 us. By ratios 3.5 of e2's 7.7% went with the reading low parts, and 4.2% stay. Some of what stays is still holds, since GpSimd's residuals and decays read on: square_low:7b takes 1.53 us beside residual:6, and TensorE waits 0.57 us for it. The rest points to what this expectation calls O, lateness of the exchanged steps themselves; it has a part in e2, though not in the change, by e3. TensorE on its slowest core, core 0, has waits of another kind:

```profile
69.98 0.74 PE L971 MATMUL ring<-xth,wh_k 128*128 128x256 f32 x4 [1.83 <-DVE S L891]
...
101.64 0.74 PE L971 MATMUL ring<-wh_o,yh 128*128 128x256 f32 x4 [1.52 <-DVE X L943]
```

Those are k:5 and project:2 on their banks, the waits of [rows 6] grown from 0.22 and 0.30 us. On VectorE square_low:3, k_decay:1 and q_decay:0 now stand ahead of s_add:1, which k:5 waits for; that they are the cause was not tried. In the new orders no such wait is left.

**e14, e9 and the warm-up back,** the edits of e9 and e8.

> The changed kernel with GpSimd's low parts and residuals cut to at most 256 columns, and warm:8 back behind turn:0: whether the two repairs add. The cut alone gave 147.9, the warm-up alone 0.8 us on the kernel whose GpSimd only writes. If they add: 147.1 us. If the wait moved by the warm-up is refilled by the holds behind it at 25 to 40 us, 147.9 as with the cut alone.

146.86 us, ratio 1.017 for 1.0215: 0.65 us by ratios, so the two about add. It is the fastest version that computes everything with the exchange in it, and still slower than the kernel before. None of the runs with full arithmetic beats that one.

## Why the prediction was wrong

The step that failed is part 4. It said of the low parts and residuals exchanged that "All of it lies beside TensorE", on the ground that "I walked every product with the durations above", and took +0.1 us with an upper bound of 1.1. That walk moved GpSimd's steps to new times and left VectorE's durations as they were. In the run VectorE's steps with their operands in SBUF are longer where they begin behind a GpSimd subtraction: 13.9 us more stretching, and e3 shows that 9 to 10 us of time hang on it (1.0677 to 0.9994). The term was not mis-sized; its mechanism, one engine holding another, was not in the sum, and rival C, new waits from slow low parts, had neither its cause nor its size.

The Trainium skill, page SBUF — State Buffer, section Who interferes with whom, states it: a VectorE instruction with two SBUF inputs contends with a GpSimd instruction that reads SBUF, not with one that only writes; one in a two-port mode, which tensor_scalar can enter, contends with any; the second to issue blocks until the first finishes. Every cell of e12's table agrees, and in e5, where GpSimd's subtraction was the one that got longer, the trace does not show which was issued first. By that rule a reader of the two orders could have listed the meetings before the run. The prediction drew on the Trainium skill for TensorE's forms alone.

The rows at hand said it too. The 1536 ns of [rows 8] were taken as GpSimd's price for a low part. They were 1.29 us and a hold.

The other parts, by the traces:
- **Part 1.** Forecast +0.6 us with turn:0 at 7.9, turn:1 at 14.2, ffn_v:1 at 23.3. Measured 8.09, 14.23 and 23.51, thus +0.77 against [rows 2], and 0.8 us in e8. The number came out in part by luck. From turn:1 to ffn_v:1 a core at full clock took 9.53 us before [rows 3], and the forecast took 0.95 us off. In e3 it is 8.63 us, as forecast, but in the changed kernel, with w_low:fr held and TensorE waiting 0.56 us for it, 9.28 us, thus 0.65 us more. On the slowest core that is as much as the low clock cost before, which it does not show at the start; cores 2, 3 and 6 do, and take 10.06 to 10.08 us.
- **Part 2.** The waits ahead of k:5, project:2 and y_turn:6 are gone in the changed kernel. That ahead of turn:7 is 0.91 us, by a held norm:7; in e3, with few holds left, it is gone, and turn:6 has one of 0.37 us, behind a norm:6 that is still 0.5 us too long.
- **Part 3.** Forecast +0.9 us, bound 1.4. The five groups sum to 1.27 us more than paired ones. The upper price of 0.17 us a change, rival E's, was the nearer one. What the prediction did not say is that the pairs have a price of their own, the wait of 1.96 us in e7.
- **Part 5.** Right: on VectorE, ffn_out:7b and residual:7b stand at 148.49 and 148.93 us with nothing between them.
- **The rest of the sum.** e3 is the change without its reading low parts, and lands at a ratio of 0.9994, where the forecast was 144.1 to 144.03. So the other parts, together, were sized well; whether by errors that cancel, at tenths of a us, the runs do not settle.

The prediction named what would refute it, "a new wait over 0.5 us between 27 and 138 us". There are six, one of them (turn:7) grown from 0.26 us.

## What to carry to other kernels

When steps move between VectorE and GpSimd, don't add up busy times: list for each GpSimd instruction that reads SBUF which VectorE instruction begins inside it, and charge every one with two SBUF operands, and every layernorm-like one, the rest of GpSimd's length. The start times must come from a walk, and a hold moves every later meeting, so such a list is an estimate. Put beside long GpSimd steps those of VectorE that read PSUM, transpose or take statistics; where that cannot be had, cut GpSimd's steps into pieces (256 columns won back 4.6 of 6.8% here, and cost the kernel before nothing that can be told). A group whose mean is above its shortest member is a question to ask of the trace, not a price.

## What was unexpected of the hardware

- The direction of a hold is not given by which step the trace shows to begin first. In e5 GpSimd's step begins 0.38 us ahead and is still the one that gets longer (2.34 to 3.20 us), by more than the 0.63 us of VectorE's instruction. VectorE's instruction was queued without a wait there, and behind a wait in e12, where it was held. That this decides it is not shown: in e5 layernorm's form, queued the same way, was held by a write that had begun 0.40 us ahead (0.23 to 0.70 us).
- A write of GpSimd holds VectorE's layernorm form (0.41 to 0.74 us) and no two-operand one (0.69 and 0.69).
- A wait of 0.47 us behind one of 1.19 us was followed by some 4 us of which most is at the lower clock (53.85 to 57.8 us in the changed kernel), so here a hold on VectorE was paid a second time on TensorE.
